# Moving the next group's projections 1.5 units up, and its first two score steps into the period ahead

## The chip, the cores and the metric

The kernel runs on one core of one Trainium2 chip. The metric is device time in microseconds: the median of three runs before the change is 656.72 us (656.62 to 657.64). One further execution was taken with the hardware profiler; it took 656.96 us, and its span from first to last instruction is 655.2 us. All rows below are of that execution.

## The reference

32 sequences of 128 tokens with 128 features pass through four residual blocks, `x = x + block(x, ...)`:

1. a low-rank adapter (rank 16) chosen by one of 4 languages for each sequence, plus the language's embedding;
2. attention of a second tensor `s` (queries) on `x` (keys and values), 16 heads of 8 features, with a length mask and one extra score of each query with its own key;
3. a mixture of one chosen expert and two shared dense nets (128 to 512 to 128, relu), weighed by a softmax over 3 that is computed from token 0;
4. a mixture of two chosen experts and three shared nets, weighed likewise over 4.

```
score_prev = einsum('bhqd,bhkd->bhqk', q, k[:, :, :l1]) * SCALE     # masked
score_self = (q * k[:, :, l1:]).sum(-1, keepdims=True) * SCALE
weights = softmax(concatenate([score_prev, score_self], -1))
attn = weights[..., :-1] @ v_prev + weights[..., -1:] * v_self
```

Everything is float32. The kernel computes the shared nets with operands split into a high and a low part of type fp32r, three passes for a product.

## The kernel before, in words

The 32 sequences are cut into 8 groups of 4 (one matmul of 512 columns covers a group). While the nets of blocks 3 and 4 run for group j, the adapter and the attention of later groups are slipped in between. The frame is a list of 32 units for a group. Unit u has a first half `f1(u)` (128 rows to one chunk of 512 hidden values) and a second half `f2(u)` (back to 128). Units 0 to 3 and 12 to 19 are experts (8 recorded matmuls of 128 columns in each half, lines 902 and 935); units 4 to 11 and 20 to 31 are shared nets (3 recorded matmuls of 512 columns in each half, lines 655, 656, 660). `f2(u-1)` is issued behind `f1(u)`, and two further second halves stand at units 11 and 31.

For a shared unit ScalarE copies the high part with relu (`h_hi`, line 1144), then VectorE computes the low part (`h_lo`, line 1426), and `f2(u)` needs both; `f1(u)` needs both of unit u-2.

One written-out order, `START`, `SECOND`, six times `STEADY` (periods t = 2 to 7) and `LAST`, is walked by every engine; each engine executes the handlers that it has for a step, in that order, and waits on semaphores for the others. In period t a step marked `f` is of the nets of group t-1, `l` of those of group t-2, `a` of the attention of group t, and `p` of the preparation of group t+1. A key of 20.5 in the table puts steps behind the second half issued with unit 20, a key of 20 ahead of it but behind `f1(20)`. In period 7 there is no next group, so its `p` steps are left out.

The steps that the change touches:

- `lora1` (TensorE line 690, VectorE `adapt`), `lora2` (TensorE line 696, VectorE line 1321: x1), `split_s` and `split_x` (ScalarE high parts, line 1002; VectorE low parts, line 1190), `proj` (TensorE 9 matmuls with `w_hi`, `w_lo`; ScalarE keys, k_self, q; VectorE keys' padding, four `k_heads`, `k_self`), `proj_v`, `self` (TensorE line 732; GpSimd fills `vpad`), `q_heads` (VectorE line 1352, four of them).
- `S(i, b)` (TensorE line 743, 8 recorded matmuls) computes the scores of sequence b of group i into the four PSUM banks 0 to 3. `M(i, k)` (VectorE line 1361) takes the maxima of one half of them: `M` 0 and 1 read what `S` 0 wrote, `M` 2 and 3 what `S` 1 wrote. Since all of these scores use the same four banks, `S(i, b)` for b over 0 waits for all maxima of sequence b-1:

```
wait(pe, dve_max, 8 * i + 2 * b)
```

SyncE issues the loads of `x` and `s` and of the experts' weights; none of the steps that the diff moves issues a DMA.

Of the kernel before, what the change touches and what calls it, by code (L numbers as in the profile page):

```python
# [70 lines left out]
def p(name, k=0):  # L71

    return 1, name, k


def a(name, k=0):

    return 0, name, k


def f(name, k=0):

    return -1, name, k


def l(name, k=0):

    return -2, name, k


def among_units(steps_at, started=0):


    steps = []
    for u in range(UNITS):
        if u >= started:
            steps.append(f("f1", u))
        steps += steps_at.get(u - 0.25, [])
        if u == L3_FIRST - 1:
            steps += [f("f2", u - 1), f("f2", u)]  # L100
        steps += steps_at.get(u, [])
        if u not in (0, L3_FIRST - 1, L3_FIRST):
            steps.append(f("f2", u - 1))
        steps += steps_at.get(u + 0.5, [])
    return steps + [f("f2", UNITS - 1)]


def join(*maps):

    return {u / 4: [s for m in maps for s in m.get(u / 4, [])] for u in range(4 * UNITS)}  # L110


def heads(step, name):
# [32 lines left out]
     29.5: [p("q_heads", 0)], 30: [p("self"), p("q_heads", 1)], 30.5: [p("q_heads", 2)], 31: [p("q_heads", 3)],  # L146
     31.5: [p("S", 0), p("M", 0)]}), started=2)

STEADY = among_units(join(
    {0: [f("split2"), a("M", 1)], 0.5: [a("S", 1), a("M", 2)], 1: [a("M", 3)], 1.5: [l("hid", 1), a("S", 2), a("M", 4)],  # L150
     2: [l("logit", 1), a("M", 5), l("soft", 1)],
     3.5: [a("S", 3), a("M", 6), l("mix3", 0)], 4.5: [a("M", 7), l("mix3", 1)], 5.5: [a("mexp"), l("mix3", 2)],
     6.5: [a("mt"), l("mix3", 3)], 7: [a("m_heads", 0), a("m_heads", 1)],
# [5 lines left out]
     12: [p("load"), a("X", 7), a("fin", 0)], 13: [f("split3")], 14: [a("AV", 2)], 14.5: [a("rec", 0), a("rec", 1)],  # L159
     15.5: [a("AV", 3), a("att", 0)], 16.5: [a("fin", 1)], 17: [a("rec", 2)], 17.5: [a("rec", 3)],  # L160
     18.5: [a("att", 1), p("load_s"), p("lora1"), p("pad")], 19.5: [a("wo")], 
     21.5: [p("lora2")], 22: [p("split_s")], 22.5: [p("split_x")], 24.5: [p("proj"), p("proj_v", 0), p("proj_v", 1)],
     27: [p("self")], 28: [p("q_heads", 0)], 28.5: [p("q_heads", 1)], 29: [p("q_heads", 2)], 29.5: [p("q_heads", 3)],
     30: [p("S", 0), p("M", 0)]}))

LAST = among_units(join(
    {0: [f("split2")], 1.5: [l("hid", 1)], 2: [l("logit", 1), l("soft", 1)], 3.5: [l("mix3", 0)], 4.5: [l("mix3", 1)],
# [7 lines left out]
def cond_resid_kernel(nc, xT, sT, lens, labels, langs, loraA, loraBe, wqkvo, vecs, shared, experts2,  # L175
# [8 lines left out]
    with ExitStack() as ctx:  # L184
        def sb(name, shape, dt=F32):
            return ctx.enter_context(nc.sbuf_tensor(name, shape, dt))
# [79 lines left out]
        q_heads = sb("q_heads", [P, J, NB, P])  # L266
# [217 lines left out]
        def walk(handlers, schedule, t):  # L484

            for ahead, name, k in schedule:
                if name in handlers and (not isinstance(t, int) or 0 <= t + ahead < groups):
                    handlers[name](t + ahead, k)

        def run(handlers, engine):  # L490

            last = groups - 1
            walk(handlers, START, 0)
            walk(handlers, SECOND, 1)
            for t in range(2, groups):
                walk(handlers, STEADY, t)
            walk(handlers, LAST, last + 1)

        block = ctx.enter_context(nc.Block())
# [3 lines left out]
        def _(sp):  # L503
# [61 lines left out]
            def mix_bank(j, layer):  # L565
                if layer == 0:
                    return
                for pair in range(NB // 2):
                    two = slice(2 * pair, 2 * pair + 2)
                    sp.wait_ge(dve_last, 3 * NB + 2 * (pair + 1))  # L570
                    sp.dma_start(out[j, :, two], x3[:, two]).then_inc(stored, 16)

            run({"consts": constants, "stage": stage, "split_w": split_w, "load": load, "load_s": load_s,
                 "f1": refill, "mix3": mix3, "mix_bank": mix_bank}, sp)
            sp.wait_ge(stored, 16 * (groups - 1 + NB // 2))
# [4 lines left out]
        def _(pool):  # L580
# [56 lines left out]
            def mix3(j, n):  # L637
# [6 lines left out]
                if n:  # L644
                    wait(pool, mixed3, 4 * j + n)
                nc.gpsimd.tensor_tensor(x3[:], x3[:], term, ALU.add).then_inc(mixed3, 1)

            run({"split_s": split_s, "self": self_, "self_sub": self_sub, "self_w": self_w, "att": att,
                 "split2": split2,
                 "mix3": mix3}, pool)  # L650
# [12 lines left out]
        def _(pe):  # L663
# [323 lines left out]
            def logit(j, layer):  # L987
# [4 lines left out]
                                 start=True, stop=True).then_inc(pe_logit, 1)  # L992

            run({"warm": warm, "warm_v": warm_v, "biases": biases, "lora1": lora1, "lora2": lora2, "proj": proj, "proj_v": proj_v, "self": self_, "S": S, "half": half, "mt": mt_, "pair_t": pair_t, "E": E, "E_first": E_first, "E_half": E_half, "E_keys": E_keys, "E_max": E_max,
                 "AV": AV, "wo": wo, "first_wo": first_wo, "f1": f1, "f2": f2, "hid": hid_, "tok_h": tok_h, "tok_o": tok_o,
                 "logit": logit}, pe)
# [600 lines left out]
```

## Time and profile before

| | |
|---|---|
| median of 3 runs | 656.72 us |
| profiled execution | 656.96 us, span 655.2 us |
| TensorE (PE) busy | 634.5 us, 97% |
| its weight loads (PEld) | 476.8 us, 73% |
| VectorE (DVE) busy | 397.9 us, 61% |
| ScalarE (ACT) busy | 336.4 us, 51% |
| GpSimd (POOL) busy | 137.7 us, 21% |
| mean granted TensorE clock | 0.989 |

Busy time is the sum of durations as the profiler gives them. Matmuls overlap in the array, and the duration of one runs on while the next has begun: a 512-column matmul shows 0.39 us where the next begins 0.23 us later. So what a step costs TensorE is read from the distance between starts, and a pause of a few tenths of a microsecond shows as a longer distance and not as idle time.

The first period of the form `STEADY` (t = 2) begins at 137.07 us, the next four at 214.30, 290.80, 367.30 and 443.80 us, period 7 at 520.3 us.

### The profile page before, as it was taken

Reading aid. Unit: us, or ns where it says so; the run is one execution under the profiler, and the core shown is the slowest. Engines: PE = TensorE matmul, PEld = TensorE weight load, DVE = VectorE, ACT = ScalarE, POOL = GpSimd, SP = SyncE. Lnnn points to the kernel's source line nnn. Section 1 sums busy time; section 2 is a strip of 40 time slices with the busy share of each in tenths; the row PEclk is TensorE's granted clock in tenths of the full one; section 3 lists DMA queues with packets and bytes.
Section 4 is the critical chain, followed back from the end, with each engine's and each line's share of the span. In section 5 each row is a group of like instructions: output and inputs, shape, how many; then the busy total and the mean of one; then the engine's idle time right before and its main releaser. Section 6 shows DMA issues by size and latency. Waiting matters only on the chain.

```text
span 655.2 us, 12470 instructions
## 1 busy us (share of the span) xinstructions
PE 634.5 (97%) x4662; PEld 476.8 (73%) x4662; DVE 397.9 (61%) x829; ACT 336.4 (51%) x540; POOL 137.7 (21%) x199
## 2 busy tenths in 40 slices
PE   8969999999999999999999999999999999999996
PEld 6447676576787768777687767877687776979785
DVE  5887744874566638665566745676386655542426
ACT  3835375537545374544736375453745447354442
POOL 2211030036002430026002070024300260006000
PEclk9979899999999999999999999999999999999999
DMA  7044042013160313404061131603134040604100
GB/s 276 16 162 165 13 161 99 18 35 126 66 210 1 113 49 138 138 2 144 17 230 47 35 126 65 210 1 108 55 136 139 1 141 5 226 33 146 63 3 17
DMA packets 20147, 61.16 MB, mean 93 GB/s; under 512 B 3380, under 2 KB 3832, under 8 KB 20088
## 3 DMA queue, kind: packets, MB, share of 16 engines
q1 hardware_dynamic: 19224, 60.05, 27.0%
q8 instruction: 38, 0.62, 0.4%
q10 hardware_dynamic: 864, 0.32, 0.2%
q14 instruction: 21, 0.17, 0.1%
HBM read 58.26 MB, written 2.10 MB: 92 GB/s over the span
## 4 chain that ended last, share of the span: by engine, by line
PE 85%; DVE 8%; ACT 4%; issue 2%; POOL 0%; DVEq 0%; ACTq 0%; POOLq 0%
PE banks L902 14%; PE banks L935 13%; PE banks L655 13%; PE banks L660 12%; PE banks L656 11%; PE banks L743 4%; PE banks L852 4%; PE banks L828 3%; DVE m_nat L1361 2%; PE banks L957 2%; ACT m_heads L1090 2%; ACT h_hi L1144 1%; PE banks L727 1%; PE banks L690 1%; PE banks L696 1%
## 5 line engine op out<-in xcount | busy, mean ns | idle before, releaser
L1426 DVE SCALAR_TENSOR_TENSOR h_lo<-banks,h_hi 128x512 fp32r<-128x512 f32 x160 | 110.2, 689 | 130.6 <-ACT h_hi L1144 130.2
L1144 ACT ACTIVATE h_hi<-banks 128x512 fp32r<-128x512 f32 x160 | 95.7, 598 | 107.7 <-PE banks L660 103.7
L902 PEld LDWEIGHTS banks<-x,ring 128*128 128x128 f32 x768 | 94.7, 195 | 21.6 <-issue 11.6
L902 PE MATMUL banks<-x,ring 128*128 128x128 f32 x768 | 104.8, 282 | 1.6 <-DVE x L1515 0.8
L935 PE MATMUL banks<-h_ex,ring 128*128 128x128 f32 x768 | 103.6, 278 | 0.0
L935 PEld LDWEIGHTS banks<-h_ex,ring 128*128 128x128 f32 x768 | 94.5, 192 | 6.2 <-ACT h_ex L1141 2.1
L1361 DVE TENSOR_REDUCE m_nat<-banks 128x8 f32<-128x1024 f32 x64 | 76.5, 1217 | 26.5 <-PE banks L743 25.6
L1141 ACT ACTIVATE h_ex<-banks,wab_g 128x512 f32<-128x512 f32 x64 | 44.0, 688 | 68.0 <-PE banks L902 67.6
L1085 ACT ACTIVATE probs<-banks 128x1024 f32<-128x1024 f32 x64 | 64.4, 1026 | 26.6 <-PE banks L835 25.4
L655 PE MATMUL banks<-x_hi,sh_hi 128*128 128x512 f32 (+1 forms) x168 | 74.1, 441 | 0.0
L655 PE MATMUL banks<-h_hi,sh_hi 128*128 128x512 f32 x160 | 70.1, 438 | 0.4
L660 PE MATMUL banks<-h_lo,sh_hi 128*128 128x512 f32 x160 | 65.4, 408 | 2.0 <-DVE h_lo L1426 1.8
L660 PE MATMUL banks<-x_lo,sh_hi 128*128 128x512 f32 (+1 forms) x168 | 65.0, 387 | 0.0
L656 PE MATMUL banks<-x_hi,sh_lo 128*128 128x512 f32 (+1 forms) x168 | 64.8, 386 | 0.0
L656 PE MATMUL banks<-h_hi,sh_lo 128*128 128x512 f32 x160 | 62.7, 392 | 0.0
L655 PEld LDWEIGHTS banks<-h_hi,sh_hi 128*128 128x128 f32 x160 | 30.0, 187 | 27.4 <-ACT h_hi L1144 11.0
L1144 ACT ACTIVATE h_ex<-banks 128x512 f32<-128x512 f32 x32 | 19.1, 597 | 51.1 <-PE banks L902 51.1
L630 POOL TENSOR_TENSOR kf<-s,k_self 128x256 f32<-128x256 f32 x16 | 11.6, 726 | 158.4 <-DVE k_self L1409 158.4
L592 POOL TENSOR_TENSOR vpad<-v_sb,mask_g 128x128 f32<-128x128 f32 x32 | 15.9, 496 | 133.8 <-ACT v_sb L1070 133.8
L1158 ACT ACTIVATE outs<-banks 128x512 f32<-128x512 f32 x54 | 32.3, 597 | 22.6 <-PE banks L660 16.9
L655 PEld LDWEIGHTS banks<-x_hi,sh_hi 128*128 128x128 f32 x168 | 31.7, 189 | 16.3 <-issue 9.0
L660 PEld LDWEIGHTS banks<-h_lo,sh_hi 128*128 128x128 f32 x160 | 30.0, 188 | 17.2 <-DVE h_lo L1426 11.2
(187 smaller groups left out, 921.3 us busy)
## 6 DMA issues: line engine op xcount, KB each, us to landing
ring<-experts SPq DMA_DIRECT2D x96, 512.0 KB, 4.1
x<-xT SPq DMA_DIRECT2D x8, 256.0 KB, 2.8
s<-sT SPq DMA_DIRECT2D x8, 256.0 KB, 3.6
out<-x SPq DMA_DIRECT2D x7, 256.0 KB, 2.0
ring<-shared SPq DMA_DIRECT2D x3, 512.0 KB, 6.3
outs<-shared SPq DMA_DIRECT2D x2, 512.0 KB, 8.1
wraw<-wqkvo SPq DMA_DIRECT2D x1, 256.0 KB, 5.1
const<-consts ACTq DMA_DIRECT2D x1, 256.0 KB, 5.6
```

The costliest lines, as they stand in the source:

```text
L655: nc.tensor.matmul(out_ap, a_hi, b_hi, start=start, stop=False)
L656: nc.tensor.matmul(out_ap, a_lo, b_hi, start=False, stop=False)
L660: return nc.tensor.matmul(out_ap, a_hi, b_lo, start=False, stop=stop)
L743: last = nc.tensor.matmul(scores(i, b)[:, g], q[rows, b], k_heads[rows, :, b, :], start=True, stop=True)
L902: last = nc.tensor.matmul(bank[:, cc * P:cc * P + P], ring[:, n % RING, cc * P:cc * P + P], src, start=True, stop=True)
L935: last = nc.tensor.matmul(bank[:, c * P:c * P + P], ring[:, n % RING, F + cc * P:F + cc * P + P], h_ex[:, u % 2, cc], start=(cc == 0 and o ...
L1085: nc.scalar.activation(probs[:, b % 3, two].rearrange("p g j t -> p g (j t)"), exp_banks(i, k), ACT.Exp).then_inc(act_exp, 1)
L1141: nc.scalar.activation(dst, bank_h[u % 2], ACT.Relu, scale=wab_g[:, o - SUMMED, c:c + 1]).then_inc(act_unit, 1)
L1144: nc.scalar.activation(dst, bank_h[u % 2], ACT.Relu).then_inc(act_unit, 1)
L1158: nc.scalar.activation(outs[:, TILE[o]].rearrange("p b t -> p (b t)"), out_bank(j, o), ACT.Copy).then_inc(act_out, 1)
L1361: nc.vector.tensor_reduce(m_nat[:, b, heads], scores(i, b)[:, 2 * half:2 * half + 2].rearrange("p g (j t) -> p (g j) t", j=J), AXX, ALU.ma ...
L1426: nc.vector.scalar_tensor_tensor(h_lo[:, u % 2], bank_h[u % 2], 0.0, h_hi[:, u % 2].bitcast(F32), ALU.max, ALU.subtract).then_inc(dve_lo, 1)
```

## The change

In every `STEADY` period the preparation of the next group is written 1 to 1.5 units further up, and `M(1)`, `S(1)` and `M(2)` of the next group are done at the end of the period ahead rather than at the start of its own. The first steady period keeps the old beginning (`FIRST_SCORES`), since `SECOND` is unchanged; the periods after it begin with `SCORES`.

```diff
-STEADY = among_units(join(
-    {0: [f("split2"), a("M", 1)], 0.5: [a("S", 1), a("M", 2)], 1: [a("M", 3)], 1.5: [l("hid", 1), a("S", 2), a("M", 4)],
+FIRST_SCORES = {0: [f("split2"), a("M", 1)], 0.5: [a("S", 1), a("M", 2)], 1: [a("M", 3)], 1.5: [l("hid", 1), a("S", 2), a("M", 4)]}
+SCORES = {0: [f("split2"), a("M", 3)], 1.5: [l("hid", 1), a("S", 2), a("M", 4)]}
+
+STEADY = {
...
      18.5: [a("att", 1), p("load_s"), p("lora1"), p("pad")], 19.5: [a("wo")], 
-     21.5: [p("lora2")], 22: [p("split_s")], 22.5: [p("split_x")], 24.5: [p("proj"), p("proj_v", 0), p("proj_v", 1)],
-     27: [p("self")], 28: [p("q_heads", 0)], 28.5: [p("q_heads", 1)], 29: [p("q_heads", 2)], 29.5: [p("q_heads", 3)],
-     30: [p("S", 0), p("M", 0)]}))
+     20: [p("lora2")], 20.5: [p("split_s")], 21: [p("split_x")], 23: [p("proj"), p("proj_v", 0), p("proj_v", 1)],
+     25.5: [p("self")], 26.5: [p("q_heads", 0)], 27: [p("q_heads", 1)], 27.5: [p("q_heads", 2)], 28: [p("q_heads", 3)],
+     28.5: [p("S", 0), p("M", 0)], 29.5: [p("M", 1)], 30: [p("S", 1), p("M", 2)]}
...
-                walk(handlers, STEADY, t)
+                walk(handlers, among_units(join(SCORES if t > 2 else FIRST_SCORES, STEADY)), t)
```

## Rows read from the trace of the kernel before

**Rows 1.** The page, part 1: busy time and share of the span.

```profile
PE 634.5 (97%) x4662; PEld 476.8 (73%) x4662; DVE 397.9 (61%) x829; ACT 336.4 (51%) x540; POOL 137.7 (21%) x199
```

**Rows 2.** Busy time by stretch: window, length, then each engine, clock, DMA.

```profile
137.10:214.30 77.20, 76.44 (x572) 57.46 (x571) 48.59 (x99) 40.65 (x65) 17.80 (x25) 1.00 0.28 93
...
443.80:520.30 76.50, 76.42 (x572) 57.47 (x572) 47.66 (x98) 40.65 (x65) 17.80 (x25) 1.00 0.28 94
```

**Rows 3.** Timeline of TensorE around a period's end: start, length, what, [idle before].

```profile
285.52 0.39 PE L655 MATMUL banks<-x_hi,sh_hi 128*128 128x512 f32 x1
...
286.30 1.14 PE L743 MATMUL banks<-k_heads,q 32*128 32x512 f32 x8
287.37 0.51 PE L655 MATMUL banks<-h_hi,sh_hi 128*128 128x512 f32 x1
...
288.18 0.40 PE L655 MATMUL banks<-x_hi,sh_hi 128*128 128x512 f32 x1
...
288.88 0.39 PE L655 MATMUL banks<-h_hi,sh_hi 128*128 128x512 f32 x1
...
289.73 0.50 PE L655 MATMUL banks<-h_hi,sh_hi 128*128 128x512 f32 x1
...
290.79 1.05 PE L902 MATMUL banks<-x,ring 128*128 128x128 f32 x8
291.77 1.14 PE L743 MATMUL banks<-k_heads,q 32*128 32x512 f32 x8
```

**Rows 4.** Timeline of VectorE over the same stretch.

```profile
287.68 1.22 DVE L1361 TENSOR_REDUCE m_nat<-banks 128x8 f32<-128x1024 f32 x1
289.71 0.69 DVE L1426 SCALAR_TENSOR_TENSOR h_lo<-banks,h_hi 128x512 fp32r<-128x512 f32 x1 [0.81 <-ACT h_hi L1144]
290.31 1.21 DVE L1361 TENSOR_REDUCE m_nat<-banks 128x8 f32<-128x1024 f32 x1
292.98 2.35 DVE L1361 TENSOR_REDUCE m_nat<-banks 128x8 f32<-128x1024 f32 x2 [1.45 <-PE banks L743]
```

**Rows 5.** Timeline of ScalarE: the high part of unit 31.

```profile
289.08 0.60 ACT L1144 ACTIVATE h_hi<-banks 128x512 fp32r<-128x512 f32 x1 [2.07 <-PE banks L660]
```

**Rows 6.** Timeline of TensorE at the first steady period's start, second scores.

```profile
138.81 1.14 PE L743 MATMUL banks<-k_heads,q 32*128 32x512 f32 x8 [0.68 <-DVE m_nat L1361]
```

**Rows 7.** Timeline of VectorE there: both maxima of the first sequence.

```profile
136.40 2.35 DVE L1361 TENSOR_REDUCE m_nat<-banks 128x8 f32<-128x1024 f32 x2
```

**Rows 8.** Timeline of VectorE ahead of the projections.

```profile
272.40 0.68 DVE L1190 TENSOR_TENSOR x_lo<-x,x_hi 128x512 fp32r<-128x512 f32 x1
273.00 0.68 DVE L1426 SCALAR_TENSOR_TENSOR h_lo<-banks,h_hi 128x512 fp32r<-128x512 f32 x1
```

**Rows 9.** Timeline of TensorE: both adapter matmuls, the output projection, the projections' start.

```profile
262.07 1.07 PE L690 MATMUL banks<-x,lora_a 128*64 128x512 f32 x2
...
264.07 1.06 PE L935 MATMUL banks<-h_ex,ring 128*128 128x128 f32 x8
264.96 1.02 PE L865 MATMUL banks<-kf,wraw 128*128 128x512 f32 x2
...
268.81 1.02 PE L696 MATMUL banks<-adapt,lora_be 68*128 68x512 f32 x2
269.26 0.79 PE L655 MATMUL banks<-x_hi,sh_hi 128*128 128x512 f32 x1
...
273.10 0.39 PE L655 MATMUL banks<-h_hi,sh_hi 128*128 128x512 f32 x1
...
273.73 0.51 PE L660 MATMUL banks<-h_lo,sh_hi 128*128 128x512 f32 x1
274.08 0.40 PE L655 MATMUL banks<-x_hi,w_hi 128*128 128x512 f32 x1
```

**Rows 10.** Busy time by stretch, around the last half-clock stretch.

```profile
74.60:78.00 3.40, 2.62 (x16) 2.01 (x20) 0.50 (x4) 1.08 (x2) 0.00 (x0) 1.00 0.00 0
78.00:81.40 3.40, 3.40 (x18) 2.25 (x11) 3.02 (x14) 0.39 (x3) 0.00 (x0) 0.50 0.00 0
```

## The prediction

> **What bounds the kernel now.** I read the page's shares first: TensorE is busy 97% of the span [rows 1]. The busy time by period says where: the four steady periods from 214.30 us on last 76.50 us each (the last of them is shown), with 76.42 us of TensorE at full clock, while VectorE has 47.66 us and ScalarE 40.65 us. The first steady period has the same work and lasts 77.20 us with 76.44 us of TensorE: the one idle stretch at its start, 0.68 us, is paid in full [rows 2, 6]. So TensorE's order of work is the end of everything, any other pause put into it is paid likewise, and work taken off VectorE's queue is worth only what TensorE waits for it. Because durations of matmuls overlap, the smaller pauses have to be read from distances between starts. A shared half unit is 0.70 us (288.18 to 288.88), an expert's 0.89 us (264.07 to 264.96) [rows 3, 9].
>
> By that measure TensorE pauses in few places of a period that the change could reach:
> - At the period's end, second half 30 starts at 288.88 and second half 31 only at 289.73, 0.85 us later instead of 0.70; the latter lasts to 290.79, 1.06 us [rows 3]. This is unit 31's own chain: its first half starts at 288.18, ScalarE begins its high part at 289.08, VectorE its low part at 289.71 [rows 3 to 5].
> - Ahead of the projections: second half 23 starts at 273.10, its passes should follow each 0.23 us, but the third starts at 273.73 and not at 273.56, and the projections at 274.08 and not at 273.96. That is 0.29 us. VectorE had put the low part of x (272.40) ahead of the low part of unit 23 (273.00, no idle time ahead of it) [rows 8, 9].
> - The second scores, at 291.77, follow first half 0 after 0.98 us, which is 0.89 us and 0.09 us for the change of kind: no wait there. Their input, the maxima M1, ended at 290.31 + 1.21 = 291.52 [rows 3, 4]. What the change takes out of the period's start was not waiting for anything.
>
> **The change, part by part.**
>
> *1. The second scores S1 in the period ahead.* The new order behind first half 28 is, on TensorE: f2(27), S0, f1(29), f2(28), f1(30), S1, f2(29), f1(31), f2(30), f2(31). On VectorE: h_lo(28), q_heads 3, M0, h_lo(29), M1, h_lo(30), M2, h_lo(31). M1 stands behind h_lo(29), and S1 may not overwrite its banks before M1 is done. I count from the start of S0 as zero.
> - TensorE: S0 takes 1.07 us (286.30 to 287.37), the shared half behind scores 0.81 (287.37 to 288.18), the next 0.70, and the one ahead of scores 0.78 (285.52 to 286.30) [rows 3]. S1 could start at 1.07 + 0.81 + 0.70 + 0.78 = 3.36.
> - VectorE: maxima start 1.21 us behind the start of their scores (291.77 to 292.98), so M0 runs from 1.21 to 2.4 [rows 3, 4]. First half 29 starts at 1.07. ScalarE begins a high part 0.90 us behind the first half's start (288.18 to 289.08), here 0.11 more, because the half behind scores is 0.81 and not 0.70: 2.08. The low part starts 0.63 later (289.08 to 289.71): 2.71. The instruction behind it starts 0.60 later (289.71 to 290.31): M1 at 3.31 [rows 3 to 5]. It ends at 3.31 + 1.21 = 4.52. At the first steady period's start, S1 began 0.06 us behind the end of its maxima (136.40 + 2.35 = 138.75, then 138.81), and TensorE had been idle for 0.68 us [rows 6, 7]. So S1 starts at 4.58.
> - The pause is 4.58 - 3.36 = 1.22 us. Queued behind S1 on TensorE are f2(29), f1(31) and all the rest, and nothing later has slack to give it back: unit 31's own chain starts with f1(31), behind the pause, and keeps its 0.85 and 1.06 us.
>
> Low bound 0.26 us: M1 directly behind M0, as in rows 7, so S1 at 1.21 + 2.35 + 0.06 = 3.62. High bound 1.82 us: another 0.60 us instruction of ScalarE ahead of h_hi(29), a copy of outputs, say. The copy due there, for output 6, follows f2(27), which ends before S0, so I take 1.22.
>
> The order that makes the pause can be seen today: VectorE was idle for 0.81 us ahead of 289.71 while the scores for M1 lay ready (S0 was over when f2(29) started, at 287.37), and M1 still ran behind h_lo, at 290.31 [rows 3, 4].
>
> *2. S1, M1 and M2 out of the period's start.* S1 itself costs the same in either place. Between two expert halves: 0.09 ahead, 1.07, and about 0.1 behind. Between two shared halves: 0.08 ahead, 1.07, 0.11 behind [rows 3]. M1 to M3 were beside TensorE's work and nothing waited for them at 291.77. M3 now begins the period and has all of f1(0), f1(1), f2(0) and hid to hide in before S2. I take 0; bounds -0.05 and +0.1 us, the latter if f2(0), now without S1's 1.07 us ahead of it, reaches its hidden values early.
>
> *3. Projections earlier.* lora2, the splits, proj, both values' projections, self and the q_heads keep their matmuls and their mutual distances (lora2 to proj is three units before and after); they issue no DMA and pass none on SP's queue. GpSimd's vpad work shifts up with them beside idle time. Two things differ.
> - proj now follows first half 23, with second half 22 still to come. The splits stand two units of low parts earlier, and the pause of 0.29 us ahead of the projections [rows 8, 9] has no cause: the low part of x is due 0.7 us before proj by my count. Saving 0.29 us; bounds 0 (the low part of unit 21, now behind that of s, comes just as its third pass needs it) and 0.29.
> - lora2 stood between shared halves, where it took 0.45 us (268.81 to 269.26) and lengthened the next matmul from 0.39 to 0.79, in all 0.85. It now stands between first half 20 and second half 19, an expert's. The nearest row is lora1 among experts: 262.07 to 264.07 is 2.00 us for it and one expert half of 0.89, so 1.11, less the 0.08 that a shared half pays anyway ahead of an expert's: about 1.02 [rows 3, 9]. That is 0.17 more; I take 0.16, bounds -0.1 and +0.35 (the 1.11 and the 0.09 ahead in full).
>
> Cover gone is checked in this part too: behind proj, VectorE's block of copies and k_heads lies under proj_v and f2(22), and the low part of unit 24 finds it finished.
>
> *Sum.* Per changed period end 1.22 + 0 - 0.29 + 0.16 = 1.09 us. There are five (t = 2 to 6; in t = 7 there is no next group): 5.45 us. On the profiled execution's 656.96 us that is 662.4 us; the median of the runs stands 0.24 us lower, so 662.2 us.
>
> **The rivals.**
>
> *A, the maxima come in time (the change does not hurt, nor help).* If M1 follows M0 at once, the pause is 0.26: per period 0.26 - 0.29 + 0.16 = 0.13, in all +0.65, 657.4 us. For it: rows 7, where two maxima run together. Against it: that was with no low part written between them, and 290.31 shows M1 behind one with 0.81 us of idle time lost.
>
> *B, faster: the end of the period was VectorE's fault.* If M0, behind the low part of unit 30, were what makes second halves 30 and 31 late, then S0 two units earlier would give back 0.15 + 0.36 = 0.51 us there, and with M1 in time the period wins 0.51 + 0.29 - 0.16 = 0.64 us: -3.2 us, 653.5 us. It decides from the point where VectorE has no idle time ahead of the low part of unit 31. Against it: it has 0.81 us there, and waits for ScalarE [rows 4].
>
> *C, slower still: the clock.* A stretch of 3.40 us at half clock stands at 78.00 [rows 10]; ahead of it TensorE was busy for 2.62 of 3.40 us, part of that with matmuls of 4 columns. A stretch at half clock does half the work, 1.70 us lost. If each new pause brought one, 5 x (1.09 + 1.70) = 14.0 us, 670.7 us. For it: 1.22 us of pause together with the short ones at the end. Against it: around the pause all matmuls have 512 columns, and the 0.68 us of idle time at 138.81, close to matmuls of 4 columns, left the clock at 1.00 for that whole period [rows 2, 6]. The Trainium skill, "TensorE: Matmul & The Clock Gate", section "Part 1: The HAM clock gate", has it that an idle TensorE falls back from 2.4 to 1.2 GHz and must be busy again to rise; by that rule a pause has a second price, and the two levels in rows 10 agree with it.
>
> **How the numbers follow.** Forecast 0.80, A 0.09, B 0.06, C 0.05. The forecast's own bounds, by all the terms at their likely ends (pause 1.0 to 1.4, saving 0.1 to 0.29, lora2 0 to 0.35), are +0.7 to +1.6 a period, 660.2 to 664.7 us. The range is 659.8 to 664.8 us, which leaves out A, B and C. Two tenths of a per cent, 1.3 us, is about what a measurement tells from no change. Faster takes B, 0.06; same takes A, 0.09; slower the rest, 0.85.
>
> **What would show it.** In the changed kernel's timeline of TensorE the second scores of each changed period's end have over 1 us of idle time ahead of them, released by m_nat; the steady periods from 137 us on last some 77.6 us and not 76.5; VectorE runs h_lo between the two single maxima; third pass of second half 23 follows after 0.23 us and the projections start without a pause. I am wrong if the idle time there is under 0.5 us, if the periods keep 76.5 us, or if the granted clock falls below 1.00 in them.

## The result, and the profile after

The changed kernel is slower by one per cent: 663.59 us median (662.37 to 664.96, 4 runs) against 656.67 us for the kernel before in the same session, ratio 1.0103 (95% interval 1.0080 to 1.0126), so 6.9 us more. 662.2 us was forecast. The profiled execution took 663.93 us, span 662.2 us, against 655.2 us before.

The page of the changed kernel, part 1:

```profile
PE 635.6 (96%) x4662; PEld 476.5 (72%) x4662; DVE 398.3 (60%) x829; ACT 335.2 (51%) x540; POOL 137.8 (21%) x199
```

The same instructions with nearly the same busy times as in [rows 1] (TensorE 1.1 us more), and 7.0 us more span: the time is in pauses. Who made TensorE wait, from 137 us on (us in total, times, longest):

```profile
PE banks L745 <- DVE m_nat L1363: 6.5, 6, 1.2
```

One cause, six times; before, it was 0.7 us, once. Five of the six are the ends of periods 2 to 6, the sixth is the start of period 2, which the change left alone. Busy time by period (window, length, then TensorE, its loads, VectorE, ScalarE, GpSimd, clock):

```profile
137.40:217.10 79.70, 77.80 (x579) 57.64 (x578) 50.92 (x101) 40.56 (x65) 17.79 (x25) 1.00 0.26 90
217.10:295.00 77.90, 76.68 (x572) 57.49 (x572) 47.73 (x98) 40.45 (x65) 17.82 (x25) 1.00 0.27 92
...
450.60:528.40 77.80, 76.57 (x571) 57.39 (x571) 47.66 (x98) 40.45 (x65) 17.81 (x25) 1.00 0.28 92
```

Read by the starts of its first matmuls, a steady period of full kind lasts 77.83 us where it lasted 76.50 [rows 2]: 1.33 us more. Period 2 gains a second S1 and keeps its old one; period 7 loses its own (67.10 us, before 68.26). The granted clock is 1.00 in all these stretches.

The end of period 3, timeline of TensorE in the changed kernel, to be laid beside [rows 3]:

```profile
285.90 1.14 PE L745 MATMUL banks<-k_heads,q 32*128 32x512 f32 x8
286.97 0.51 PE L657 MATMUL banks<-x_hi,sh_hi 128*128 128x512 f32 x1
...
288.48 0.39 PE L657 MATMUL banks<-x_hi,sh_hi 128*128 128x512 f32 x1
...
290.49 1.14 PE L745 MATMUL banks<-k_heads,q 32*128 32x512 f32 x8 [1.16 <-DVE m_nat L1363]
291.56 0.50 PE L657 MATMUL banks<-h_hi,sh_hi 128*128 128x512 f32 x1
292.36 0.39 PE L657 MATMUL banks<-x_hi,sh_hi 128*128 128x512 f32 x1
...
293.04 0.39 PE L657 MATMUL banks<-h_hi,sh_hi 128*128 128x512 f32 x1
...
293.89 0.50 PE L657 MATMUL banks<-h_hi,sh_hi 128*128 128x512 f32 x1
...
294.95 1.95 PE L904 MATMUL banks<-x,ring 128*128 128x128 f32 x16
296.79 1.13 PE L937 MATMUL banks<-h_ex,ring 128*128 128x128 f32 x8
297.75 0.95 PE L959 MATMUL banks<-outs,gw_sb 128*128 128x4 f32 x8
```

S0 starts at 285.90 and S1 at 290.49, 4.59 us later. First half 30 starts at 288.48, and S1 should have followed 0.78 us later, at 289.26: a pause of 1.23 us. Behind it nothing is given back: 293.04 to 293.89 and 293.89 to 294.95 are the same 0.85 and 1.06 us as before. VectorE over the same stretch, beside [rows 4]:

```profile
287.11 1.23 DVE L1363 TENSOR_REDUCE m_nat<-banks 128x8 f32<-128x1024 f32 x1
288.61 0.69 DVE L1428 SCALAR_TENSOR_TENSOR h_lo<-banks,h_hi 128x512 fp32r<-128x512 f32 x1 [0.28 <-ACT h_hi L1146]
289.22 1.21 DVE L1363 TENSOR_REDUCE m_nat<-banks 128x8 f32<-128x1024 f32 x1
290.35 0.68 DVE L1428 SCALAR_TENSOR_TENSOR h_lo<-banks,h_hi 128x512 fp32r<-128x512 f32 x1
```

M0, then 0.28 us of idle time, the low part of unit 29, then M1, which ends at 290.43; S1 begins 0.06 us later.

Two other stretches of the period were in the sum. At the adapter and the splits (TensorE, with VectorE and then ScalarE in the fences behind it):

```profile
267.09 0.80 PE L657 MATMUL banks<-x_hi,sh_hi 128*128 128x512 f32 x1
...
268.19 1.02 PE L698 MATMUL banks<-adapt,lora_be 68*128 68x512 f32 x2
269.05 1.05 PE L937 MATMUL banks<-h_ex,ring 128*128 128x128 f32 x8
269.86 0.48 PE L657 MATMUL banks<-x_hi,sh_hi 128*128 128x512 f32 x1
...
272.02 0.39 PE L657 MATMUL banks<-h_hi,sh_hi 128*128 128x512 f32 x1
...
272.64 0.50 PE L662 MATMUL banks<-h_lo,sh_hi 128*128 128x512 f32 x1
272.98 0.40 PE L657 MATMUL banks<-x_hi,sh_hi 128*128 128x512 f32 x1
...
273.68 0.40 PE L657 MATMUL banks<-x_hi,w_hi 128*128 128x512 f32 x1
```

```profile
271.29 0.69 DVE L1192 TENSOR_TENSOR s_lo<-s,s_hi 128x512 fp32r<-128x512 f32 x1 [0.99 <-ACT s_hi L1004]
271.90 0.68 DVE L1428 SCALAR_TENSOR_TENSOR h_lo<-banks,h_hi 128x512 fp32r<-128x512 f32 x1
```

```profile
270.14 0.60 ACT L1160 ACTIVATE outs<-banks 128x512 f32<-128x512 f32 x1 [1.16 <-PE banks L937]
270.64 0.62 ACT L1004 ACTIVATE s_hi<-s 128x512 fp32r<-128x512 f32 x1
271.16 0.59 ACT L1146 ACTIVATE h_hi<-banks 128x512 fp32r<-128x512 f32 x1
```

The pause ahead of the projections is gone (272.98 to 273.68 is a plain 0.70 us), but second half 21 has one of the same size: it starts at 272.02 and lasts 0.96 us, because its third pass waits for the low part of unit 21, which began at 271.90 and ended at 272.58. The pass starts 0.16 us late (at 272.64, where 0.23 us a pass gives 272.48), and the next half follows it after 0.34 us and not 0.23. Unit 21 stood behind `s` on two engines. On ScalarE its high part came at 271.16, behind that of `s` and 1.02 us behind the output copy of 270.14; in e7 below, where the two high parts are in the other order, it comes 0.70 us behind that copy (268.56 to 269.26), so `s` costs it 0.32 us there. On VectorE the low part of `s` held it from 271.79 (0.63 us behind the high part) to 271.90, 0.11 us more. And lora2 costs no more than in its old place: 1.10 + 0.86 + 0.81 = 2.77 us from first half 20 to first half 21, where first half 20 and second half 19 alone took 1.11 + 0.80 = 1.91 us (265.42 to 267.33 in the trace before), so 0.86 us, as before (0.85) [rows 9].

### The profile page after: what moved, and what is told of

It is laid out like the page before. It is cut to its first block, busy times and chain, and to the rows that moved or that the text cites. A ratio compares the mean times of both kernels' runs of the same rounds, so it can differ in the third digit from the quotient of the medians.

```text
span 662.2 us, 12470 instructions
## 1 busy us (share of the span) xinstructions
PE 635.6 (96%) x4662; PEld 476.5 (72%) x4662; DVE 398.3 (60%) x829; ACT 335.2 (51%) x540; POOL 137.8 (21%) x199
## 4 chain that ended last, share of the span: by engine, by line
PE 86%; DVE 9%; ACT 3%; issue 2%; POOL 0%; DVEq 0%; ACTq 0%; POOLq 0%
PE banks L904 13%; PE banks L657 13%; PE banks L937 13%; PE banks L662 12%; PE banks L658 11%; PE banks L745 4%; PE banks L854 4%; PE banks L830 4%; DVE m_nat L1363 3%; PE banks L959 2%; PE banks L729 1%; PE banks L692 1%; PE banks L837 1%; DVE h_lo L1428 1%; ACT h_hi L1146 1%
## 5 line engine op out<-in xcount | busy, mean ns | idle before, releaser
L904 PE MATMUL banks<-x,ring 128*128 128x128 f32 x768 | 103.4, 282 | 1.6 <-DVE x L1517 0.8
L657 PE MATMUL banks<-h_hi,sh_hi 128*128 128x512 f32 x160 | 68.7, 430 | 0.4
```

What stands on the lines that cost most here:

```text
L657: nc.tensor.matmul(out_ap, a_hi, b_hi, start=start, stop=False)
L904: last = nc.tensor.matmul(bank[:, cc * P:cc * P + P], ring[:, n % RING, cc * P:cc * P + P], src, start=True, stop=True)
```

## The experiments

All are steady-period tables of the changed kernel with a few steps moved; the arithmetic is the same in all. e1 to e4 ran on one chip beside 29 runs of the kernel before (657.10 us median), e5 to e8 on another beside 15 (656.92 us).

**e1_proj_only: the projections up, the scores not.**

```diff
-     28.5: [p("S", 0), p("M", 0)], 29.5: [p("M", 1)], 30: [p("S", 1), p("M", 2)]}
+     28.5: [p("S", 0), p("M", 0)]}
-                walk(handlers, among_units(join(SCORES if t > 2 else FIRST_SCORES, STEADY)), t)
+                walk(handlers, among_units(join(FIRST_SCORES, STEADY)), t)
```

> Only the projections (and S0, M0) stay further up; M1, S1, M2 are back at the start of every period. Theory 1 (the pause ahead of S1 is the change's cost, the moved projections are neutral): second half 21 keeps its new pause of 0.27 us, the old one of 0.29 us ahead of proj is gone, lora2 costs what it did; periods of 76.5 us, 656.7 us (655.9 to 657.5). Theory 2 (moving the projections is what costs, by VectorE and ScalarE queues): most of the loss stays, over 660 us.

Measured: 657.22 us, ratio 1.0001 (0.9991 to 1.0012). Periods by busy time:

```profile
215.10:291.60 76.50, 76.43 (x571) 57.49 (x571) 47.79 (x98) 40.59 (x65) 17.84 (x25) 1.00 0.29 94
```

76.50 us, as before. Second half 21 takes 0.96 us in it, too. The moved projections are neutral: a pause of 0.27 us has taken the place of one of 0.29. All of the loss comes with M1, S1 and M2 in the period ahead.

**e2_m1_early and e3_m1_late: M1 ahead of the low part of unit 29, or behind that of unit 30.**

```diff
-     28.5: [p("S", 0), p("M", 0)], 29.5: [p("M", 1)], 30: [p("S", 1), p("M", 2)]}
+     28.5: [p("S", 0), p("M", 0), p("M", 1)], 30: [p("S", 1), p("M", 2)]}        # e2
+     28.5: [p("S", 0), p("M", 0)], 30: [p("M", 1), p("S", 1), p("M", 2)]}        # e3
```

> The changed kernel with M1 written directly behind M0, ahead of the low part of unit 29. Theory 1 (M1 is late because it stands behind h_lo(29) in VectorE's queue): S1 can start 0.06 us behind 1.21 + 2.35 us from S0's start, pause 0.26 us and not 1.23; 5 x 0.97 = 4.8 us less than the changed kernel, 658.7 us. Theory 2 (S1 waits for something else, or TensorE would lose the time elsewhere, the low part of unit 29 now being late): no gain, 662 to 664 us.

Measured: 659.37 us, ratio 1.0032 (1.0021 to 1.0043). TensorE in e2:

```profile
286.65 0.39 PE L657 MATMUL banks<-x_hi,sh_hi 128*128 128x512 f32 x1
...
287.70 1.14 PE L745 MATMUL banks<-k_heads,q 32*128 32x512 f32 x8 [0.20 <-DVE m_nat L1363]
```

1.05 us from first half 30 to S1, less 0.78: a pause of 0.27 us, 0.26 forecast. The period is 76.87 us and not 77.83. By the two ratios e2 is 4.7 us under the change, 4.8 forecast. One step of VectorE moved past one other gives back 0.96 us of the pause's 1.23, and the low part of unit 29, which now starts 3.5 us behind S0 and not 2.7, holds nobody. So the pause's length is set by M1's place in VectorE's queue, with S1's own place unchanged. That S1 has to wait for M1 at all is the code's `wait` for the four shared banks, which no run took away.

> The changed kernel with M1 one low part later, behind that of unit 30. Theory 1: from S0's start first half 30 starts at 2.57, its high part at 3.47, its low part at 4.10, M1 at 4.70, S1 at 5.97, pause 2.61 us and not 1.23; 5 x 1.38 = 6.9 us more than the changed kernel, 670.5 us. Theory 2 (part of a pause is given back at the period's end): clearly less than that, 664 to 667 us.

Measured: 675.36 us (673.68 to 677.16, 4 runs), ratio 1.0273 (1.0245 to 1.0301): 4.9 us more than theory 1 has, and theory 2 is out. The periods of e3, then stretches at the pauses that end periods 2, 3 and 4:

```profile
137.70:221.20 83.50, 80.22 (x580) 59.47 (x579) 51.22 (x101) 40.56 (x65) 17.79 (x25) 0.96 0.26 86
221.20:301.90 80.70, 78.09 (x572) 58.07 (x571) 47.59 (x98) 40.47 (x65) 17.83 (x25) 0.98 0.28 89
301.90:382.40 80.50, 77.89 (x572) 58.66 (x572) 47.82 (x98) 40.45 (x65) 17.81 (x25) 0.98 0.28 89
382.40:461.60 79.20, 76.59 (x572) 57.39 (x571) 47.76 (x98) 40.44 (x65) 17.78 (x25) 1.00 0.27 91
461.60:540.80 79.20, 76.59 (x571) 57.36 (x571) 47.72 (x98) 40.45 (x65) 17.82 (x25) 1.00 0.29 90
...
214.00:220.00 6.00, 5.69 (x17) 3.40 (x18) 1.55 (x3) 0.60 (x1) 0.00 (x0) 0.50 0.00 0
292.60:295.80 3.20, 0.77 (x4) 0.30 (x2) 2.46 (x3) 0.62 (x2) 0.00 (x0) 1.00 0.00 0
295.80:299.20 3.40, 3.29 (x11) 1.59 (x12) 1.19 (x2) 0.00 (x0) 0.00 (x0) 0.50 0.00 0
377.70:381.10 3.40, 3.40 (x12) 2.72 (x9) 1.23 (x1) 0.45 (x1) 0.00 (x0) 0.50 0.00 0
```

And S1 on TensorE at the second and third of them:

```profile
295.91 2.09 PE L745 MATMUL banks<-k_heads,q 32*128 32x512 f32 x8 [2.54 <-DVE m_nat L1363]
...
376.61 1.14 PE L745 MATMUL banks<-k_heads,q 32*128 32x512 f32 x8 [2.54 <-DVE m_nat L1363]
```

The pause is 3.39 us from first half 30 to S1, less 0.78: 2.61 us, to the hundredth what was counted. In the last two periods that is all, and they last 79.22 and 79.24 us, where 77.83 + 1.38 = 79.21. In the first three the granted clock fell to half. In two of them it fell during the pause, and S1 took 2.02 us instead of 1.07; in the third S1 still ran at full clock (1.07 us) and the fall came right behind it. Periods 3 and 4 are 1.5 and 1.3 us longer than 79.21. Period 2, where the half clock held for over 6 us and not 3.4, is 83.53 us: 2.4 us more than its 79.74 us in the changed kernel plus 1.38. These 2.4 + 1.5 + 1.3 = 5.2 us are what theory 1 lacked. What I had as rival C, a second price of a pause, is real at 2.6 us. It is not paid at 1.23.

**e8_m1_behind_q_heads: a pause between the two.**

```diff
-     25.5: [p("self")], 26.5: [p("q_heads", 0)], 27: [p("q_heads", 1)], 27.5: [p("q_heads", 2)], 28: [p("q_heads", 3)],
-     28.5: [p("S", 0), p("M", 0)], 29.5: [p("M", 1)], 30: [p("S", 1), p("M", 2)]}
+     25.5: [p("self")], 26.5: [p("q_heads", 0)], 27: [p("q_heads", 1)],
+     28.5: [p("S", 0), p("M", 0)], 29.5: [p("q_heads", 2), p("q_heads", 3), p("M", 1)], 30: [p("S", 1), p("M", 2)]}
```

> The changed kernel with q_heads 2 and 3 between the low part of unit 29 and M1: M1 is 2 x 0.39 us later and the pause ahead of S1 2.0 us, between the 1.23 us of the change and the 2.61 us of e3. Theory 1 (pauses add up and nothing else): 5 x 0.78 = 3.9 us more than the changed kernel, all clocks 1.00 from the second period on. Theory 2 (the granted clock falls behind pauses that are long enough, as in three of e3's five): 1.2 to 1.5 us more on top for each fall, so up to 7 us more again.

Measured: 668.67 us (667.32 to 672.24, 4 runs), ratio 1.0194 (1.0165 to 1.0223). TensorE in the profiled execution (667.63 us):

```profile
291.64 1.14 PE L745 MATMUL banks<-k_heads,q 32*128 32x512 f32 x8 [1.96 <-DVE m_nat L1363]
```

and its period 3, busy time:

```profile
217.50:296.10 78.60, 76.58 (x571) 57.39 (x571) 47.76 (x98) 40.45 (x65) 17.82 (x25) 1.00 0.28 91
```

The pause is 2.81 - 0.78 = 2.03 us, the periods 78.6 us at full clock: theory 1, for this execution. The four runs have mean clocks of 0.991, 0.990, 0.986 and 0.983 with 667.6, 667.3, 669.7 and 672.2 us. The slower two look like executions in which the clock did fall behind some pauses, but they have no timeline, so that is not shown.

**e4_s1_later: S1 behind first half 31.**

```diff
-     28.5: [p("S", 0), p("M", 0)], 29.5: [p("M", 1)], 30: [p("S", 1), p("M", 2)]}
+     28.5: [p("S", 0), p("M", 0)], 29.5: [p("M", 1)], 31: [p("S", 1), p("M", 2)]}
```

> The changed kernel with S1 and M2 behind first half 31 and not behind first half 30. Theory 1: S1 is then due 4.65 us behind S0's start, M1 is done at 4.52, no pause; and S1 stands between first half 31 and second half 30, so that unit 31's own chain (0.15 and 0.36 us of waiting) is covered. Periods of about 76.1 us, 654.6 us. Theory 2 (the wait only moves): 660 us or more. Theory 3 (the pause goes, unit 31's chain still waits): 657.3 us.

Measured: 655.22 us, ratio 0.9973 (0.9962 to 0.9984): 0.3% faster than before, 1.3% faster than the change by the two ratios. TensorE in e4:

```profile
287.71 0.39 PE L657 MATMUL banks<-x_hi,sh_hi 128*128 128x512 f32 x1
...
288.50 1.14 PE L745 MATMUL banks<-k_heads,q 32*128 32x512 f32 x8
289.57 0.51 PE L657 MATMUL banks<-h_hi,sh_hi 128*128 128x512 f32 x1
...
290.38 0.40 PE L657 MATMUL banks<-h_hi,sh_hi 128*128 128x512 f32 x1
...
291.08 0.27 PE L904 MATMUL banks<-x,ring 128*128 128x128 f32 x1
```

No idle time ahead of S1, and second half 31 takes 0.70 us and not 1.06: S1's 1.07 us stand where TensorE had waited for unit 31's own two parts. Second half 30 takes 0.81, which is the price behind any scores. The period is 76.07 us.

**e6_scores_only: e4's scores with the projections where they were before the change.**

```diff
-     20: [p("lora2")], 20.5: [p("split_s")], 21: [p("split_x")], 23: [p("proj"), p("proj_v", 0), p("proj_v", 1)],
-     25.5: [p("self")], 26.5: [p("q_heads", 0)], 27: [p("q_heads", 1)], 27.5: [p("q_heads", 2)], 28: [p("q_heads", 3)],
-     28.5: [p("S", 0), p("M", 0)], 29.5: [p("M", 1)], 30: [p("S", 1), p("M", 2)]}
+     21.5: [p("lora2")], 22: [p("split_s")], 22.5: [p("split_x")], 24.5: [p("proj"), p("proj_v", 0), p("proj_v", 1)],
+     27: [p("self")],
+     28: [p("q_heads", 0)], 28.5: [p("S", 0), p("M", 0), p("q_heads", 1)], 29.5: [p("M", 1), p("q_heads", 2)], 30: [p("q_heads", 3)], 31: [p("S", 1), p("M", 2)]}
```

> The projections stand where they stood before the change (lora2 21.5 to self 27); only S0, M0, M1, S1 and M2 are in the period ahead, with S1 behind first half 31, and the four q_heads between them. Theory 1 (S0 doesn't need the earlier projections, only the place of S1 counts): as e4, periods of 76.1 us, 0.3% under the kernel before. Theory 2 (without the move VectorE and ScalarE are too full there, S1 waits): 657 us or more.

Measured: 655.41 us, ratio 0.9984 (0.9975 to 0.9993), periods of 76.1 us. The periods came out as forecast, the median less so: 0.16% under the kernel before, where 0.3% was expected; its interval and e4's overlap. The projections didn't have to move for S0, M0, M1 and S1 to stand in the period ahead. The moved projections by themselves bring nothing, by e1 and by this.

**e5_splits_apart and e7_change_splits_apart: one low part of the nets between any two of the preparation's; e5 on e4, e7 on the change.**

```diff
-     20: [p("lora2")], 20.5: [p("split_s")], 21: [p("split_x")], 23: [p("proj"), p("proj_v", 0), p("proj_v", 1)],
+     20: [p("lora2")], 21: [p("split_s")], 22: [p("split_x")], 23.5: [p("proj"), p("proj_v", 0), p("proj_v", 1)],
```

> S1 behind first half 31 as before it in e4, and one low part of the nets between any two of the preparation's: split_s at 21, split_x at 22, proj at 23.5. Theory 1 (second half 21 pauses 0.27 us because the low parts of s, of unit 21 and of x stand in one row on VectorE): no pause at 21, 22 or 23 and none ahead of proj; 5 x 0.27 = 1.3 us less than e4, periods of 75.8 us, 1.0 to 1.5 us below e4. Theory 2 (three low parts have to go somewhere, the pause moves on): as e4.

> The changed kernel with split_s at 21, split_x at 22, proj at 23.5, S1 where the change has it. Theory 1: the pause ahead of S1 stays 1.23 us, the one in second half 21 goes; 1.3 us less than the changed kernel. Theory 2: the 0.27 us moves to another half unit, no difference.

Measured: e5 653.63 us, ratio 0.9951 (0.9938 to 0.9965); e7 661.83 us, ratio 1.0083 (1.0069 to 1.0097). VectorE in e5:

```profile
268.34 0.69 DVE L1428 SCALAR_TENSOR_TENSOR h_lo<-banks,h_hi 128x512 fp32r<-128x512 f32 x1 [1.16 <-ACT h_hi L1146]
268.94 0.68 DVE L1192 TENSOR_TENSOR s_lo<-s,s_hi 128x512 fp32r<-128x512 f32 x1
269.72 0.69 DVE L1428 SCALAR_TENSOR_TENSOR h_lo<-banks,h_hi 128x512 fp32r<-128x512 f32 x1
270.33 0.68 DVE L1192 TENSOR_TENSOR x_lo<-x,x_hi 128x512 fp32r<-128x512 f32 x1
```

and its period 3, busy time:

```profile
214.00:289.80 75.80, 75.74 (x572) 57.60 (x571) 47.68 (x98) 40.62 (x65) 17.79 (x25) 1.00 0.29 94
```

The low part of unit 21 now runs ahead of that of s. Second halves 21, 22 and 23 take 0.69 us each and the projections start without a pause; e5's periods last 75.80 us (e4 76.07), e7's 77.57 us (the change 77.83), with its pause ahead of S1 still 1.23 us. So this pause is of the same kind as the large one: a result that TensorE waits for, behind a step that nobody waits for yet. Both runs put the copies of `s` behind those of unit 21 on ScalarE and VectorE alike, so they don't tell the two queues apart. e5 is the fastest of all, 0.5% under the kernel before.

## Why the prediction came out as it did, point by point

The sign, the mechanism and its size were right; of the smaller terms three were off, and the sum was 5.45 us where 6.9 were measured.

- *The pause of 1.22 us.* Measured 1.23 in all of the changed kernel's full periods, with the forecast order on VectorE. e2 (0.27 for 0.26 counted), e8 (2.03 for 2.0) and e3 (2.61 for 2.61) move it along the count, and e1 takes it away. Five times 1.23 is 6.15 us. That no part of it is given back held as well: the end of the period keeps its 0.85 and 1.06 us.
- *"Saving 0.29 us", the pause ahead of the projections.* This step failed. The pause there went, as forecast, but one of 0.27 us stands in second half 21, so 0.02 us was saved. That is the end that I had named as the bound, yet the bound's reason (the low part of unit 21 comes just as its third pass needs it) would have cost nothing; it came 0.16 us late and cost 0.11 more behind it. I had named the low part of `s` on VectorE, and not the high part of `s` on ScalarE, which is the larger share of the delay (0.32 us against 0.11). Worth 5 x 0.27 = 1.35 us.
- *"That is 0.17 more", lora2.* Failed too, the other way: 0. I took the cost from lora1 among expert halves, where it was 1.11 us; between a shared half and an expert half lora2 cost 0.86 us, as between two shared ones. That is 0.8 us less. This miss hid part of the others, which is luck: with lora2 right and the rest as forecast, the sum would have been 4.65 us, farther from 6.9.
- *"S1 itself costs the same in either place".* Mis-sized. At the period's start f1(0), S1, f1(1) and f2(0) took 0.98 + 1.07 + 1.00 + 0.89 = 3.94 us; without S1 they take 294.95 to 297.75 in the trace after, 2.80 us. So S1 had cost 1.14 there, and at the period's end it costs 0.09 + 1.07 + 0.11 = 1.27. The difference, 0.13 us a period or 0.65 us, is in these three half units, 2.80 us where three plain ones of 0.89 are 2.67. `LAST` begins with the same three and has no scores among them in the kernel before either, and there they take 2.80 us too (588.55 to 591.35). So S1 at the period's start had covered 0.13 us that TensorE loses without it. My bound of +0.1 ("f2(0), now without S1's 1.07 us ahead of it, reaches its hidden values early") came near it; whether that wait makes all of it was not tried.
- Together the pause 1.23, S1 0.13, the projections' pause -0.02 (0.27 for 0.29) and lora2 0 make 1.34 us against 1.33 read. Five times 1.33 are 6.65 us. The other 0.3 us of the two profiled spans lie in `START` and `SECOND`, whose order is unchanged. They end at 137.07 us before and 137.38 after, and with this same order anywhere from 136.06 (e7) to 137.89 us (e1).
- *Rivals.* A (M1 in time) was made by e2 and was not the changed kernel; its pause was the 0.27 us counted, its period 0.37 us longer than before and not 0.13, for the same small terms. B (VectorE is to blame for the period's end) is out: in the changed kernel nothing of it came back. Yet most of those 0.51 us were to be had, 0.43 a period, by putting S1 on top of them (e4), which I had not seen. C (the clock) did not happen, at 1.00 in all steady periods, but e3 shows it at pauses of 2.61 us.

## What to carry to other kernels

Where one engine is busy all the time and walks a written order, place a step by the position in the *other* engine's queue of what it waits for: count from the start of the producer, add each queued instruction and the wait of the one ahead, and set the consumer behind that time. Moving work earlier gained nothing by itself here (e1); a long independent step (here S1, 1.07 us) earns its keep where the busy engine would wait for its own short chain anyway. And spread short preparatory steps so that none of them stands, on any engine, ahead of a result that is due within the next half unit.

## What the runs showed of the hardware

A longer pause of TensorE can have a second price, and it is not paid every time. Five pauses of 1.23 us (the change) and five of 2.03 us (e8's profiled execution) left the granted clock at 1.00; of five of 2.61 us in e3, three brought stretches at 0.50, that is 1.2 GHz and not 2.4, and two did not, in the same execution and at the same place of the period. I had not expected it to differ between equal periods. Beyond the pause a fall cost 1.3 and 1.5 us where the half clock held for 3.4 us, and 2.4 us where it held for over 6. The Trainium skill, "TensorE: Matmul & The Clock Gate", section "Part 1: The HAM clock gate", has it that an idle TensorE falls back to the half clock; e3's rows agree with the two levels.

The other is the cost of an isolated 512-column float32 matmul, read from starts: lora2 cost 0.85 us between shared (three-pass) halves and 0.86 us between a shared and an expert half, lora1 1.11 us among expert halves of 128-column matmuls. The two adapter matmuls differ in shape as well (68*128 and 128*64 in the rows), so that the neighbours make the difference is not shown. Why is open.
